# Delta-rule recurrence: W = M K and M(-kv) made ahead of the state, u = W S + M(-kv) added up in PSUM

### Which function is being tuned?

```python
def _L0_attn_ref(x, ...):                       # H = 16 heads of d = 32
    q, k = l2norm(silu(conv4(x @ Wq))), l2norm(silu(conv4(x @ Wk)))
    q = q / sqrt(d)
    v, gate, beta = silu(conv4(x @ Wv)), x @ Wg, sigmoid(x @ Wb)
    def step(S, qkvb):                          # the state S is 32 x 32 per head
        err = (v_t - k_t @ S) * b_t
        S = S + outer(k_t, err)
        return S, q_t @ S
    o = rmsnorm(scan(step)) * nw * silu(gate)
    return o @ Wo
def _L0_ffn_ref(x, weight, bias):               # both quantised to FP6 in blocks of 32
    return dequant(mx_quantize(x)) @ dequant(mx_quantize(weight)).T + bias
x = x + layernorm(attn(layernorm(x)))
x = x + layernorm(ffn(layernorm(x)))
```

### Which lines change?

The chunk's solution is written as u = W S + M(-kv) with W = M K. `prepare` makes W for chunk c (tiles of `k_tok` and `inv_t`), ScalarE copies it to `w_sb`, `values` puts M(-kv) in PSUM, and `apply` adds W S to it in the same PSUM region. z, its copy and the multiplication by a negative identity are gone; the sign is taken into `k_norm` by one more GpSimd operation. W of chunk 0 is made at the start of the body, ahead of slot 0; W of chunk c+1 behind the update of chunk c and ahead of slot 3c+2. `apply` stands ahead of slot 3c and the update ahead of slot 3c+1. The ScalarE moves follow the same order. PSUM for W lies in the bank of the output.

```diff
         bank = [ctx.enter_context(nc.psum_tensor(f"bank{b}", [P, D], F32)) for b in range(BANKS)]
 
         chain_ps = ctx.enter_context(nc.psum_tensor("chain_ps", [P, D], F32))
-        z_ps, u_ps = chain_ps[:, 0:P], chain_ps[:, P:2 * P]
+        u_ps = chain_ps[:, P:2 * P]
         state_ps = ctx.enter_context(nc.psum_tensor("state_ps", [P, D], F32))
-        o_ps = ctx.enter_context(nc.psum_tensor("o_ps", [P, D], F32))
+        o_bank = ctx.enter_context(nc.psum_tensor("o_bank", [P, D], F32))
+        o_ps, w_ps = o_bank[:, 0:P], o_bank[:, P:2 * P]
 
 
         WF = -2
...
                                          skip_group_check=first is not None)
                 return last
 
-            def read_state(g, c):
+            def prepare(g, c):
 
                 p = parity(g)
-                if c == 0:
-                    pe.wait_ge(kscale_made.sem, kscale_made.after(g, 2))
-                pe.wait_ge(rhs_made.sem, rhs_made.after(g, c))
-                pe.matmul(z_ps, minus_ident[:], kv_tok[p][:, :, c], start=True, stop=False, skip_group_check=True)
-                pe.wait_ge(state_made.sem, state_made.after(g, c))
-                pe.sem_inc(held, 1)
-                key, st = kq[p], state[c % 2]
-                tiles(z_ps, lambda r, q: key[r, 0, q, C * c:C * c + C], lambda r, q: st[r, q], first=False).then_inc(z_full.sem, 1)
-
-                pe.wait_ge(o_made.sem, o_made.after(g, c))
-                pe.sem_inc(held, 1)
-                tiles(o_ps, lambda r, q: key[r, 1, q, C * c:C * c + C], lambda r, q: st[r, q], first=True, stop=False)
-
-            def solve(g, c):
-
                 if c == 0:
                     pe.wait_ge(invt_made.sem, invt_made.after(g, 2))
                 if c == SCALED_FIRST:
                     pe.wait_ge(invt_rest.sem, invt_rest.after(g, 1))
-                pe.wait_ge(rhs_made.sem, rhs_made.after(g, c + 1))
+                pe.wait_ge(w_made.sem, w_made.after(g, c))
+                pe.wait_ge(o_made.sem, o_made.after(g, c))
                 pe.sem_inc(held, 1)
-                tiles(u_ps, lambda r, q: inv_t[r, q * NC + c], lambda r, q: rhs[r, q]).then_inc(u_full.sem, 1)
+                tiles(w_ps, lambda r, q: k_tok[p][r, q, c], lambda r, q: inv_t[r, q * NC + c], first=True).then_inc(w_full.sem, 1)
+
+            def values(g, c):
+
+                p = parity(g)
+                if c == 0:
+                    pe.wait_ge(kscale_made.sem, kscale_made.after(g, 3))
+                pe.wait_ge(u_made.sem, u_made.after(g, c))
+                pe.sem_inc(held, 1)
+                tiles(u_ps, lambda r, q: inv_t[r, q * NC + c], lambda r, q: kv_tok[p][r, q, c], first=True, stop=False)
+
+            def apply(g, c):
+
+                p = parity(g)
+                st = state[c % 2]
+                pe.wait_ge(w_made.sem, w_made.after(g, c + 1))
+                pe.wait_ge(state_made.sem, state_made.after(g, c))
+                pe.sem_inc(held, 1)
+                tiles(u_ps, lambda r, q: w_sb[r, q], lambda r, q: st[r, q], first=False).then_inc(u_full.sem, 1)
+                key = kq[p]
+                tiles(o_ps, lambda r, q: key[r, 1, q, C * c:C * c + C], lambda r, q: st[r, q], first=True, stop=False)
 
             def update(g, c):
 
...
                 return project(name[0], int(name[1]), int(part), back(g0, -1) if name == "k0" else g0,
                                gate_full if name[0] == "g" else proj_full)
 
+            def chain_step(g, c, n):
+                if n == 0:
+                    if c == 0:
+                        prepare(g, 0)
+                        values(g, 0)
+                    apply(g, c)
+                elif n == 1:
+                    update(g, c)
+                elif c + 1 < NC:
+                    prepare(g, c + 1)
+                    values(g, c + 1)
+
             def body(i, stages):
                 g1 = back(i, 1)
                 for c in range(NC):
-                    for n, step in enumerate((read_state, solve, update)):
+                    for n in range(3):
                         if "back" in stages:
-                            step(g1, c)
+                            chain_step(g1, c, n)
                         if i == 0 and (c, n) == SPREAD_AT:
                             spread_max(2)
 
...
                                bank[bank_no[f"g{half}"]][:].rearrange("p (m t) -> p m t", m=2), ACT.Silu,
                                scale=power[:, 4:5]).then_inc(gate_made.sem, 1)
 
-            def move_z(g, c):
-                act.wait_ge(z_full.sem, z_full.after(g, c + 1))
-                act.activation(rhs[:].rearrange("p q v -> p (q v)"), z_ps, ACT.Copy).then_inc(rhs_made.sem, 1)
+            def move_w(g, c):
+                act.wait_ge(w_full.sem, w_full.after(g, c + 1))
+                act.activation(w_sb[:].rearrange("p q v -> p (q v)"), w_ps, ACT.Copy).then_inc(w_made.sem, 1)
 
             def move_u(g, c):
                 act.wait_ge(u_full.sem, u_full.after(g, c + 1))
                 act.activation(u_sb[:].rearrange("p q v -> p (q v)"), u_ps, ACT.Copy).then_inc(u_made.sem, 1)
+
+            def move_at(g, c, n):
+                if n == 0:
+                    if c == 0:
+                        move_w(g, 0)
+                    move_u(g, c)
+                elif n == 1:
+                    move_state(g, c)
+                    move_o(g, c)
+                elif c + 1 < NC:
+                    move_w(g, c + 1)
 
             def move_state(g, c):
                 act.wait_ge(s_full.sem, s_full.after(g, c + 1))
...
                         square_f(g3, (17, 20).index(n))
 
                 for c in range(NC):
-                    for n, step in enumerate((move_z, move_u, move_state)):
+                    for n in range(3):
                         if rec:
-                            step(g1, c)
-                        if rec and n == 2:
-                            move_o(g1, c)
+                            move_at(g1, c, n)
                         if front:
                             front_part(3 * c + n)
                         if tail:
...
                 pool.wait_ge(scales_made.sem, scales_made.after(g, 4))
                 pool.tensor_tensor(k_norm[:].rearrange("p q c -> p (q c)"), ssk_eps[:].rearrange("p q c -> p (q c)"),
                                    plus_half[:], ALU.pow).then_inc(kscale_made.sem, 1)
+                pool.wait_ge(kscale_made.sem, kscale_made.after(g, 1))
+                pool.tensor_scalar(k_norm[:], k_norm[:], -1.0, None, ALU.mult).then_inc(kscale_made.sem, 1)
 
             def blocks_times(dst, src, scale):
                 return pool.tensor_tensor(dst.rearrange("p a b e -> p (a b) e"), src.rearrange("p a b e -> p (a b) e"),
...
 
             def scale_values(g):
                 s = kscale_made
-                pool.wait_ge(s.sem, s.after(g, 1))
+                pool.wait_ge(s.sem, s.after(g, 2))
                 pool.wait_ge(vtok_made.sem, vtok_made.after(g, 1))
-                pool.wait_ge(z_full.sem, z_full.after(back(g, 2), NC))
+                pool.wait_ge(u_full.sem, u_full.after(back(g, 2), NC))
                 blocks_times(kv_tok[parity(g)][:], v_tok[:], k_norm[:]).then_inc(s.sem, 1)
 
             def mask_gram(g, q):
```

More of the change, by code:

```diff
@@ L105, in build @@
         plus_half = sb("plus_half", [Q4 * NC])
-        minus_ident = sb("minus_ident", [P])
         x_in = sb("x_in", [NT, D])
@@ L140, in build @@
         state = [sb(f"state{p}", [Q4, C]) for p in range(2)]
-        rhs = sb("rhs", [Q4, C])
+        w_sb = sb("w_sb", [Q4, C])
         u_sb = sb("u_sb", [Q4, C])
@@ L205, in build @@
         gate_full = signal("gate_full", 2)
-        z_full = signal("z_full", NC)
+        w_full = signal("w_full", NC)
         u_full = signal("u_full", NC)
@@ L235, in build @@
         invt_rest = signal("invt_rest", 1)
-        rhs_made = signal("rhs_made", NC)
+        w_made = signal("w_made", NC)
         u_made = signal("u_made", NC)
@@ L242, in build @@
         quant_made = [signal(f"quant{n}_made", 6, WF) for n in range(NT)]
-        kscale_made = signal("kscale_made", 2)
+        kscale_made = signal("kscale_made", 3)
         hist_step = signal("hist_step", 4)
@@ L384, in scale_o @@
             eng.wait_ge(o_turned.sem, o_turned.after(back(g, 1), NT))
-            eng.wait_ge(kscale_made.sem, kscale_made.after(last_front(back(g, -1)), 2))
+            eng.wait_ge(kscale_made.sem, kscale_made.after(last_front(back(g, -1)), 3))
             eng.tensor_tensor(o_scaled[:, cs].rearrange("p c q v -> p (c q) v"), o_tok[parity(g)][:, cs].rearrange("p c q v -> p (c q) v"),
@@ L412, in times_scale @@
             rows_times(eng, x_d[:, n], grid_q[:, n], scale_q[:, n]).then_inc(s.sem, 1)
-        filled = [(ident, 0.0), (mask_incl, 1.0), (mask_rows, 1.0), (minus_half, -0.5), (plus_half, 0.5), (minus_ident, 0.0), (ones_row, 1.0), (ones_parts, 1.0), (q_term[0], 1.0),
```

(13 more changed lines are left out.)

### Where does the old version spend its time?

One profiled execution on the slowest core, in us unless ns is written; L12 is line 12 of the kernel. 1 busy time (PEld: TensorE's weight loads), 2 busy tenths in 40 slices (PEclk: granted clock), 3 DMA queues, 4 the chain that ended last, 5 costly groups with the idle time before them and its releaser, 6 DMA issues.

```text
span 659.3 us, 32868 instructions; the slowest of 8 cores (653.1 to 659.3 us)
## 1 busy us (share of the span) xinstructions
PE 554.1 (84%) x14475; PEld 383.3 (58%) x14475; DVE 532.7 (81%) x1278; ACT 307.4 (47%) x891; POOL 292.6 (44%) x411
## 2 busy tenths in 40 slices
PE   0277448967799799999899989998999999959995
PEld 0154327756575586568665766566766865645532
DVE  0677898799898899889988968999698989975553
ACT  1147242753365548543664257425753484233421
POOL 4003534042856435553555263725462565263341
PEclk9999868979899799999999979998999999969998
DMA  6700010012000300001200020002000200020001
GB/s 171 247 1 1 1 33 2 4 36 68 3 4 3 68 3 4 3 3 37 67 4 3 20 81 6 3 19 83 4 3 3 68 4 4 18 84 4 21 33 48
DMA packets 10324, 21.05 MB, mean 32 GB/s; under 512 B 963, under 2 KB 963, under 8 KB 10182
## 3 DMA queue, kind: packets, MB, share of 16 engines
q1 hardware_dynamic: 10182, 18.95, 9.4%
HBM read 14.75 MB, written 4.19 MB: 29 GB/s over the span
## 4 chain that ended last, share of the span: by engine, by line
PE 62%; DVE 22%; issue 9%; ACT 3%; POOL 2%; DMA 1%; SPq 0%; POOLq 0%; ACTq 0%; DVEq 0%
PE bank L510 10%; PE bank L511 7%; PE bank L603 7%; PE bank L512 7%; PE bank L545 7%; PE chain_ps L557 6%; DVE inv L1136 5%; DVE outer L1132 5%; PE bank L623 5%; PE o_ps L557 4%; DVE acc L1045 3%; PE state_ps L557 3%; PE chain_ps L567 2%; DVE w_part L993 1%; PE bank L504 1%
## 5 line engine op out<-in xcount | busy, mean ns | idle before, releaser
L1045 DVE SCALAR_TENSOR_TENSOR acc<-bank,params,acc 128x255 f32<-128x255 f32 (+2 forms) x288 | 118.7, 471 | 0.0
L1136 DVE TENSOR_TENSOR inv<-inv,outer 128x30 f32<-128x30 f32 (+14 forms) x240 | 88.4, 368 | 8.0
L1132 DVE TENSOR_TENSOR outer<-inv 128x30 f32<-128x30 f32 (+14 forms) x240 | 88.8, 370 | 6.8
L759 ACT ACTIVATE u_sb<-chain_ps 128x128 f32<-128x128 f32 x64 | 17.9, 280 | 115.8 <-PE chain_ps L557 115.7
L603 PE MATMUL bank<-w_o,o_gated 128*128 128x512 f32 x128 | 65.7, 630 | 1.3 <-issue 1.3
L623 PE MATMUL bank<-w_f,late_rows 128*128 128x512 f32 x128 | 64.8, 631 | 0.0
L545 PE MATMUL bank<-kq 32*32 32x64 f32 x2048 | 56.2, 220 | 3.6 <-issue 3.5
L1463 POOL TENSOR_TENSOR kv_tok<-v_tok,k_norm 128x1024 f32<-128x1024 f32 x8 | 15.3, 1911 | 82.4 <-issue 82.4
L1491 POOL TENSOR_TENSOR o_rstd<-o_var,minus_half 128x16 f32<-128x16 f32 x16 | 46.5, 2918 | 10.9 <-DVE o_var L1158 10.8
L545 PEld LDWEIGHTS bank<-kq 32*32 32x32 f32 x2048 | 35.3, 104 | 26.0 <-issue 25.5
L724 ACT ACTIVATE acc<-bank,params 128x256 f32<-128x256 f32 x96 | 49.2, 572 | 0.0
(11 more groups left out here) (183 smaller groups left out, 1506.3 us busy)
## 6 DMA issues: line engine op xcount, KB each, us to landing
x_in<-in_x_dram SPq DMA_DIRECT2D x8, 512.0 KB, 5.0
late_rows<-in_x_dram SPq DMA_DIRECT2D x7, 512.0 KB, 5.2
out_dram<-late_rows SPq DMA_DIRECT2D x12, 256.0 KB, 2.6
late_rows<-in_L_attn_Wk_dram SPq DMA_DIRECT2D x4, 256.0 KB, 6.6
late_rows<-in_L_attn_Wq_dram SPq DMA_DIRECT2D x4, 256.0 KB, 8.1
late_rows<-in_L_attn_Wv_dram SPq DMA_DIRECT2D x4, 256.0 KB, 8.4
late_rows<-in_L_attn_Wg_dram SPq DMA_DIRECT2D x4, 256.0 KB, 9.1
z_q<-in_L_ffn_weight_dram SPq DMA_DIRECT2D x2, 512.0 KB, 6.8
```

The source lines that it names most:

```text
L1045: dve.scalar_tensor_tensor(a[:, m, lag:], b[:, m, 0:G - lag], conv_w[:, t, 2 * half + m, j:j + 1], a[:, m, lag:], ALU.mult, ALU.add).then_ ...
L1132: dve.tensor_tensor(o, inv[:, j + 1:, j:j + 1].broadcast_to([P, n, j]), inv[:, j:j + 1, 0:j].broadcast_to([P, n, j]), ALU.mult).then_inc(s ...
L1136: dve.tensor_tensor(inv[:, j + 1:, 0:j], inv[:, j + 1:, 0:j], o, ALU.add).then_inc(s.sem, 1)
```

### What were the times without the change?

| | |
|---|---|
| times of three runs | 662.64, 694.07, 701.78 us |
| profiled execution | 661.1 us, span 659.3 us |
| TensorE busy | 554.1 us, 84% of the span |
| VectorE busy | 532.7 us, 81% |
| ScalarE busy | 307.4 us, 47% |
| GpSimd busy | 292.6 us, 44% |
| mean granted TensorE clock, 8 cores | 0.936 to 0.953 |
| chain that ended last | TensorE 62%, VectorE 22%, issue 9%, ScalarE 3% |
| TensorE's waits for the scaled inverse | 8.7 us in 3 waits |

### What was expected?

The prediction took TensorE and VectorE to share the bound in the middle of the run. From 662 us: minus 7 (chain), plus 22 (handovers), plus 8 (clock), near 685 us, range 660 to 710.

### Faster or slower?

Slower: a run takes 10.1% more time than it did.

The changed kernel takes 729.6 us (median of 4 runs, 726.9 to 730.5). Its ratio to the kernel before is 1.1011, with a 95% interval of 1.0963 to 1.1059, so it is 10.1% slower, about 67 us of 660. (The ratio compares undisturbed runs only, which is why it is larger than that of the medians: two of the runs before took 694 and 702 us.)

What follows compares the result with a forecast made beforehand.

Steps and rivals of the forecast that it cites:

- TensorE will now stand for about 4 us: Where one loop body hands over to the next: W of the first chunk needs the inverse, ahead of slot 0's projections.
- 3 to 4 us charged for each of six or seven handovers: Where one loop body hands over to the next: waits of TensorE, ScalarE and VectorE, 18 to 28 us in all.
- 8 us for the clock: After each new TensorE wait at a handover: 1 to 2 us more at the lower granted clock, about 8 us in all.
- VectorE's convolution starts about 4 us later: At the handover: ScalarE's first tap, behind chunk 0's state and output moves, starts about 6 us after the inverse, not 2.
- TensorE's own work hardly changes: Per chunk on TensorE: the two-pass identity matmul goes (0.31 us) and one set of 32 small matmuls comes (0.28 us).
- 5 to 8 us saved by the shorter chain: Over eight groups and the last body's emptier first slots: one ScalarE round trip leaves the chain, saving 5 to 8 us.

### Why the prediction fell short

It said slower, by 23 us; the kernel became 67 us slower, and the time lies above the range of 660 to 710. The main cause of the loss is that TensorE's first instruction of each group's recurrence now waits for the inverse that VectorE finishes at the very end of the body before, and that the projections which used to cover this wait stand behind it. **One added wait for the inverse in the kernel before, everything else untouched, made it 6.44% slower (interval 5.79 to 7.08), 42.5 of the 67 us.** With the same added wait but the first projections put ahead of it again, the old form lost 17 us.

The measured loss in three terms, each from a run: the wait ahead of the projections 42.5 us; 1920 more matmuls on top of it 13 us (the kernel before with the wait and with its identity matmul cut into 16 tiles was at 1.0839); the product form itself 11 us (from there to 1.1011). The last two are each uncertain by 6 to 7 us. A second pair agrees on them: one identity matmul in place of M(-kv) in the changed kernel brought the matmuls back to the old number and took off 13 to 14 us, and it was then still at 1.0819 where the old form with the wait was at 1.0644, 12 us. The prediction's sum had 30 us for the first term, nothing for the second and 7 us saved for the third, so of the 44 us that it fell short about 12 lie in the first, 13 in the second and 18 in the third.

- **"TensorE will now stand for about 4 us" at each handover: about right.** The trace shows 42.2 us in 8 waits, 5.3 each.
- **3 to 4 us charged for each of six or seven handovers and 8 us for the clock, 30 us together: right in mechanism, too small.** The wait alone, in the old form, cost 42.5 us. In the changed kernel the time from one inverse to the next grew by 7.6 us in the mean of seven, where 4 to 6 were charged. What the charge left out is the work of the first chunk that now follows the inverse: its four sets and ScalarE's copy of W take 2.3 us between the inverse and the first projection. TensorE was through the projections 7.8 us behind the inverse in the mean, where it was through 0.7 us behind it before. The clock was sized about right: the 36 projections took 5.6 us in the mean of seven handovers where they take 4.0 us at the full clock without a pause, about 1.5 us more against 1 to 2 charged. Over the whole run TensorE's busy time at the lower level, summed over 5 us stretches, grew from 47 to 93 us; an estimate from it, half of the 46, is at most 23 us, and about half of that lies outside these projections.
- **VectorE's convolution starts about 4 us later because the tap stands behind the update: too small, and not a cause by itself.** The tap started 9.1 us behind the inverse in the mean, not 6, and VectorE's wait for it rose to 59.2 us. Yet with the tap moved forward on ScalarE, to 2.2 us behind the inverse, the kernel took 728.0 us, the same. VectorE got its tap earlier and then waited 25.0 us for the squares of the output, which stood behind the update that TensorE was still late with.
- **"TensorE's own work hardly changes": the step that failed.** It compared the time of two sets (0.31 and 0.28 us) and passed over that two matmuls became thirty-two. In time they are indeed equal where long matmuls stand beside them. But the old kernel with its identity matmul cut into tiles, the same arithmetic, took 685.9 us instead of 662.3. The pauses in which TensorE waits for nothing that the profile shows ("issue") rose from 19.5 to 42.8 us; the changed kernel has 32.9. The term put at nothing is worth 25 us there, and 13 us behind the wait for the inverse. In the changed kernel's last group, where slots are empty, two such pauses stand 127 matmuls apart:

```profile
642.93 0.59 PE L557 MATMUL o_bank<-inv_t,k_tok 32*32 32x32 f32 x27 [2.08 <-issue]
643.29 0.24 PE L557 MATMUL chain_ps<-kv_tok,inv_t 32*32 32x32 f32 x2
643.33 0.24 PE L557 MATMUL o_bank<-inv_t,k_tok 32*32 32x32 f32 x2
643.34 0.66 PE L557 MATMUL chain_ps<-kv_tok,inv_t 32*32 32x32 f32 x30
644.04 0.65 PE L557 MATMUL chain_ps<-state,w_sb 32*32 32x32 f32 x32
644.46 0.66 PE L557 MATMUL o_bank<-state,kq 32*32 32x32 f32 x32
645.17 0.28 PE L557 MATMUL state_ps<-u_sb,k_tok 32*32 32x32 f32 x2
648.19 0.59 PE L557 MATMUL state_ps<-u_sb,k_tok 32*32 32x32 f32 x27 [2.74 <-issue]
```

  (TensorE's timeline, start and length in us, the pause in brackets.) From the first pause to the second the counts are 27 + 2 + 2 + 30 + 32 + 32 + 2 = 127 matmuls, each with its weight load, so about 254 instructions. The next pause, 0.69 us at 651.68, comes 126 matmuls later. In the old kernel with the tiles, pauses of 0.52, 2.57, 2.76 and 1.05 us at 595.09, 599.09, 604.47 and 608.43 us stand 126, 127 and 126 matmuls apart. The program queue's packets are 2.13 MB / 130 = 16.4 KB, and its 15 more packets are the 1920 added matmuls and their loads at 256 in a packet. The Trainium skill, Runtime: NRT & Kernel Launch, section Instruction fetch mechanics, says that an engine's program is refilled in blocks of 16 KiB, 256 instructions, which fits the spacing and the packets; it adds that crossing a block is mostly hidden; if these pauses are such crossings, here it is not: 2.08 and 2.74 us. That the pauses are this refill is inferred from spacing and size, and was not tested by itself.
- **5 to 8 us saved by the shorter chain: also failed, in its sign.** Waiting for ScalarE's copies fell from 8.3 + 2.9 to 5.1 + 0.2 us, 6 us, of which 1.5 us came back as a wait for the copy of the output, whose bank W shares. But the product form still came out about 11 us slower than the old form with the same wait and the same number of matmuls. Where it had empty slots to win in, the end of the run grew from 76.8 to 88.5 us. With one identity matmul in place of M(-kv) it was 78.6, and in the old form with the tiles alone 86.3, so there the number of matmuls is nearly all of it. What the 11 us consist of was not separated: W and its copy, the update one slot earlier, the shared bank, and the added GpSimd operation, which is busy for 3.2 us in all, are still together in it. In one profiled execution of each, the old form with wait and tiles took 19.1 us from the inverse to the first gram matmul and 86.6 from the last inverse to the end, the changed kernel 20.9 and 88.5.

That the granted clock falls at a stand and is paid for behind it is also what the Trainium skill, TensorE: Matmul & The Clock Gate, section HAM oscillation — how this bites in real kernels, describes: a wait in each round of a loop makes each following burst start at the lower clock. The trace agrees, with 0.58 and 0.56 behind the 4.42 us stand and 1.00 again from 422 us.

### What carries over to other kernels?

A rewrite that shortens a dependency chain should be checked first for what its first instruction waits for: precomputing from a late operand (here the inverse) moves the wait to the front of an in-order queue, ahead of work that used to cover it. Count instructions as well as time when a big matmul is cut into tiles; the time of a set in a dense stretch says nothing of what 30 more instructions cost where nothing long stands beside them. And a large wait on one engine is no proof that the instruction it waits for is placed wrongly: move it before believing it. When a first instruction is put behind a late operand, charge more than the stand: also all the work that used to run ahead of the operand and now follows it.

### What did the runs show of the hardware?

- In the handover that took longest from the inverse to the update, a stand of 4.42 us on TensorE was followed by a granted clock of 0.58 and 0.56 in the two 6 us stretches from 410 us, and the 36 projections behind it took 8.0 us (an issue pause of 0.78 us in them) where they take 4.0 us at the full clock. Over the seven handovers they took 4.5 to 8.0 us.
- Pauses of 0.5 to 2.8 us in TensorE's issue stand 126 or 127 small matmuls apart where these run alone. Where matmuls of 512 columns stand between them the added small matmuls did not show: the stretch from the first output projection to the turning of x took 21.9 us before and 21.7 after. Thirty more small matmuls per chunk raised the sum of the pauses from 19.5 to 42.8 us in the old form.
- The costs do not add: the same tiles cost 25 us alone and 13 us behind the wait for the inverse.
